# Node features transposed and edges laid out by the host, and the first 36 edge tiles gathered from x itself

**Trace summary.** How to read it: one execution, slowest core, us unless ns; L and a number is a source line. 1 busy time by engine, 2 the same in 40 slices (tenths; PEclk the granted TensorE clock), 3 DMA queues, 4 the chain that set the end, 5 groups by cost and what they waited for, 6 DMA issues and landing times. The chain is left out here.

```text
span 4000.2 us, 63254 instructions
## 1 busy us (share of the span) xinstructions
PE 3284.7 (82%) x15396; PEld 2214.4 (55%) x15396; DVE 2850.4 (71%) x8139; ACT 1361.9 (34%) x2122; POOL 2974.9 (74%) x3141
## 2 busy tenths in 40 slices
PE   7888878888888888887888888888888787888887
PEld 6555555555555555555555555555555555555554
DVE  5766666777777777777777777777777767777776
ACT  3333333333333333333333333333333333333332
POOL 3777777777777777777777777777777777777775
PEclk8888888888878888888888887888887888788787
DMA  7222222222222222222222222222222222222221
GB/s 221 60 59 59 59 59 63 63 63 63 61 63 63 63 63 63 61 63 62 63 63 63 62 62 63 63 63 63 63 61 63 62 63 62 63 62 62 62 63 54
DMA packets 250512, 263.75 MB, mean 66 GB/s; under 512 B 106968, under 2 KB 200354, under 8 KB 250354
## 3 DMA queue, kind: packets, MB, share of 16 engines
q0 software_dynamic: 100000, 205.00, 18.3%
q1 hardware_dynamic: 137568, 52.01, 5.1%
q10 hardware_dynamic: 12914, 6.40, 0.5%
HBM read 241.29 MB, written 28.21 MB: 67 GB/s over the span
## 5 line engine op out<-in xcount | busy, mean ns | idle before, releaser
L547 POOL DMA_INDIRECT rows<-projected,idx x3125 | 2970.3, 951 | 986.3 <-issue 930.7
L686 PE MATMUL win_ps<-msg,one_hot 128*64 128x256 f32 x6250 | 938.4, 424 | 546.8 <-DVE msg L1104 545.7
L858 ACT ACTIVATE h<-hid_ps,bias 128x448 f32<-128x448 f32 x896 | 568.3, 634 | 1448.7 <-PE hid_ps L649 884.1
L670 PE MATMUL w_ps<-w_diag,h 128*128 128x256 f32 x3136 | 988.7, 447 | 0.0
L686 PEld LDWEIGHTS win_ps<-msg,one_hot 128*64 128x64 f32 x6250 | 404.4, 144 | 984.7 <-DVE msg L1104 642.0
L1091 DVE TENSOR_TENSOR dot<-rows,unit_ps 128x384 f32<-128x384 f32 x784 | 431.2, 550 | 561.2 <-DMA rows<-projected,idx 561.0
L670 PEld LDWEIGHTS w_ps<-w_diag,h 128*128 128x128 f32 x3136 | 724.5, 231 | 126.3 <-issue 24.0
L1095 DVE TENSOR_TENSOR msg<-w_ps,rows 128x256 f32<-128x256 f32 x784 | 329.3, 420 | 230.2 <-PE w_ps L670 224.8
L1098 DVE TENSOR_REDUCE dot_sum<-dot 128x128 f32<-128x384 f32 x784 | 457.0, 583 | 0.0
L649 PE MATMUL hid_ps<-emb,w_groups 128*128 128x224 f32 x1792 | 433.0, 391 | 9.9 <-issue 9.3
L1100 DVE TENSOR_TENSOR msg<-w_ps,rows 128x384 f32<-128x384 f32 x784 | 429.3, 548 | 0.0
(11 more groups left out here) (124 smaller groups left out, 2720.4 us busy)
## 6 DMA issues: line engine op xcount, KB each, us to landing
rows<-projected,idx POOLq DMA_INDIRECT x3125, 2.5
old_sum<-node_sum SPq DMA_DIRECT2D x112, 64.0 KB
node_sum<-new_sum SPq DMA_DIRECT2D x112, 64.0 KB
ln_in<-node_sum SPq DMA_DIRECT2D x98, 64.0 KB, 1.9
node_sum<-in_x SPq DMA_DIRECT2D x1, 6250.0 KB, 23.3
out_nodes<-ln_out SPq DMA_DIRECT2D x97, 64.0 KB
x_ring<-in_x ACTq DMA_DIRECT2D x24, 256.0 KB, 4.0
projected<-proj SPq DMA_DIRECT2D x24, 256.0 KB, 4.2
```

Source lines behind the costliest of these rows:

```text
L547: pool.indirect_dma_start(rows[b][g][:, v - g * GT, :], None, table[:, :], bass.IndirectOffsetOnAxis(ap=idx[b][:, v:v + 1], axis=0))\
L670: last = nc.tensor.matmul(bank[:, 2 * P * j:2 * P * (j + 1)], h2[b][:, t * P:(t + 1) * P], w2_diag[:, :], start=False, stop=j == GT // 2 - 1)
L686: last = nc.tensor.matmul(win_ps[s * WINDOW:(s + 1) * WINDOW, 0:MSG], one_hot[b][:, v, :], msg[g][:, v - g * GT, 0:MSG], start=v < 2, stop ...
L858: nc.scalar.activation(to[:, i * HCOL:(i + 1) * HCOL], hid_ps[n % 2][:, 0:HCOL], ACT.Silu, bias=bias01[:, layer:layer + 1]).then_inc(hid_c ...
```

**Old kernel.**

| | before |
|---|---|
| median of 3 runs | 4000.67 us (3997.2 to 4003.77) |
| the profiled execution | 4002.03 us, span 4000.2 us |
| TensorE busy | 3284.7 us (82%) |
| VectorE busy | 2850.4 us (71%) |
| ScalarE busy | 1361.9 us (34%) |
| GpSimd busy | 2974.9 us (74%) |
| granted TensorE clock, mean | 0.834 |
| GpSimd, 3,125 indirect gathers (L547) | 2970.3 us busy, mean 951 ns |

**Reference program.**

```python
xs = s @ W_up0 / 32 ** 0.5                       # per node, scalars
xv = einsum('nmc,mk->nkc', v, W_up1) / 32 ** 0.5 # per node, vectors
Y1 = sqrt(3) * edge_vec / (norm(edge_vec) + 1e-12)
h = silu(radial_embedding(edge_length) @ mlp_w0 + mlp_b0)
h = silu(h @ mlp_w1 + mlp_b1)
w = (h @ mlp_w2 + mlp_b2).reshape(-1, 4, 32)     # per edge
ss, vv = xs[senders], xv[senders]                # gather
m0 = w[:, 0] * ss
m1 = w[:, 1][:, :, None] * ss[:, :, None] * Y1[:, None, :]
m2 = w[:, 2][:, :, None] * vv
m3 = w[:, 3] * (einsum('emc,ec->em', vv, Y1) / sqrt(3))
msg_s = segment_sum([m0, m3], receivers); msg_v = segment_sum([m1, m2], receivers)
x = layernorm(x + [msg_s @ W_out0, msg_v @ W_out1] / 8 / 16)
```

**Modification.** The host hands over x transposed by feature (`x_cols`, 98 tiles of 128 columns, padded), the source indices by lane for all chunks (`src_cols`), the receivers, vectors and first receivers of a chunk as one row per lane (`edge_pack`), the lengths by 16 groups, and one array with all constants. Transposes of x and of the edge rows on TensorE are gone, and so are the constants made by GpSimd. The table is filled in another order of rows (`by_part`: partition p holds 98 rows that follow each other). The first nine groups of four tiles (`RAW`) are gathered from x; each is then transposed on TensorE, copied by VectorE, projected and copied back over its rows by ScalarE. All later tiles gather from the table, and GpSimd waits for the table ahead of the first of them. The edge arithmetic on VectorE works on 28 columns per lane instead of 128, and the ramp 0..127 is kept in PSUM.

```diff
+CONSTS = {}
+for _name, _width in (("wup_raw", P), ("ident", P), ("group_rep", P), ("iota", P), ("pcol", 1), ("minus_center", 1),
+                      ("trash", 1), ("window_lane", 1), ("w0_raw", 16 * HID),
+                      ("w1_diag", P), ("w2_diag", 2 * P), ("b2", P), ("wout_raw", 2 * P), ("wout_scale", 2),
+                      ("earlier", P), ("ones", P), ("b2_mask", 3), ("bias01", 2)):
...
-        table = nc.dram_tensor("projected", (NODES, FEAT), F32).ap()
+        table = nc.dram_tensor("projected", (NODE_TILES * P, FEAT), F32).ap()
...
+        def is_raw(at, g):
+
+            return at is not None and at * GROUPS + g < RAW
...
+            def load_edges(k, b, at):
+                c = 2 * k + b
+                if from_chunk(at, 2):
+                    sp.wait_ge(gathered[b][GROUPS - 1], 16 * GT * k)
+                sp.dma_start(idx[b][:, :], src_cols[:, bass.ds(c * V, V)]).then_inc(idx_loaded[b], 16)
...
+            load_edges(0, 0, 0)
+            sp.dma_start(const[:, FIRST_CONST:ALL_CONST], consts[:, FIRST_CONST:ALL_CONST]).then_inc(const_loaded, 16)
+            load_edges(0, 1, 1)
+            by_part = table.rearrange("(p t) f -> p t f", p=P)
+            for g in range(NODE_GROUPS):
+                n = min(NG, NODE_TILES - g * NG)
                 sp.wait_ge(proj_copied, g + 1)
-                where = table[bass.ds(g * NG * P, NG * P), :].rearrange("(t p) f -> p t f", p=P)
-                sp.dma_start(where, proj[:, ring, :].rearrange("p (t f) -> p t f", f=P))\
-                  .then_inc(proj_saved[ring], 16)
...
+                sp.dma_start(by_part[:, g * NG:g * NG + n, :],
+                             proj[:, g % RING, 0:n * P].rearrange("p (t f) -> p t f", f=P))\
+                  .then_inc(proj_saved[g % RING], 16)
...
+            def table_written():
+
+                for ring in range(RING):
+                    pool.wait_ge(proj_saved[ring], 16 * len(range(ring, NODE_GROUPS, RING)))
...
-                pool.wait_ge(idx_ready, c + 1)
+                pool.wait_ge(idx_loaded[b], 16 * (k + 1))
                 for g in range(GROUPS):
                     if from_chunk(at, 2):
                         pool.wait_ge(msg_ready, GROUPS * (c - 2) + g + 1)
 
 
                         pool.sem_inc(rows_free, 1)
+                    if at is not None and at * GROUPS + g == RAW:
+                        table_written()
                     for v in group_tiles(at, g):
-                        pool.indirect_dma_start(rows[b][g][:, v - g * GT, :], None, table[:, :],
-                                                bass.IndirectOffsetOnAxis(ap=idx[b][:, v:v + 1], axis=0))\
+                        col = v % 2 * T + v // 2
+                        pool.indirect_dma_start(rows[b][g][:, v - g * GT, :], None,
+                                                x[:, :] if is_raw(at, g) else table[:, :],
+                                                bass.IndirectOffsetOnAxis(ap=idx[b][:, col:col + 1], axis=0))\
...
+            def turn_raw(n):
+
+                b, g = divmod(n, GROUPS)
+                pe.wait_ge(gathered[b][g], 16 * GT)
+                if n >= 1:
+                    pe.wait_ge(raw_copied, n)
+                for i in range(GT):
+                    last = nc.tensor.transpose(win_ps[:, i * P:(i + 1) * P], rows[b][g][:, i, :],
+                                               constant("ident"))
+                last.then_inc(raw_turned, 1)
+
+            def project_raw(n):
+
+                pe.wait_ge(raw_copied, n + 1)
+                if n >= 1:
+                    pe.wait_ge(raw_ready, n)
+                for i in range(GT):
+                    last = nc.tensor.matmul(upd_ps[:, i * P:(i + 1) * P], raw_T[:, n % 2, i * P:(i + 1) * P],
+                                            wup[:, :], start=True, stop=True)
+                last.then_inc(raw_projected, 1)
...
+            pe.wait_ge(const_step, WUP)
+            for g in range(NODE_GROUPS):
+                project_nodes(g)
+                if g == 1:
+                    spread_lengths(0, 0, 0)
+                if g >= 6 and (g - 6) % 3 == 0:
+                    turn_raw((g - 6) // 3)
+                if g >= 7 and (g - 7) % 3 == 0:
+                    project_raw((g - 7) // 3)
...
+            act.dma_start(const[:, 0:FIRST_CONST], consts[:, 0:FIRST_CONST]).then_inc(first_loaded, 16)
+            for i in range(XPARTS):
+                cols = slice(i * XPART * P, (i + 1) * XPART * P)
+                act.dma_start(xT[:, cols], x_cols[:, cols]).then_inc(x_loaded[i], 16)
...
+            def copy_raw(n):
+
+                b, g = divmod(n, GROUPS)
+                act.wait_ge(raw_projected, n + 1)
+                nc.scalar.activation(rows[b][g][:, :, :].rearrange("p v f -> p (v f)"), upd_ps[:, :], ACT.Copy)\
+                  .then_inc(raw_ready, 1)
...
+            def copy_turned(n):
+
+                dve.wait_ge(raw_turned, n + 1)
+                if n >= 2:
+                    dve.wait_ge(raw_projected, n - 1)
+                nc.vector.tensor_copy(raw_T[:, n % 2, :], win_ps[:, :]).then_inc(raw_copied, 1)
...
+                dve.wait_ge(pack_loaded[b], 16 * (k + 1))
+                nc.vector.tensor_copy(chunk_start[b][:, :], packed(b, "base0")).then_inc(start_known, 1)
+                nc.vector.tensor_tensor(by_pair(rel[:, :]), by_tile(packed(b, "dst")), spread(packed(b, "base"), 2, T),
+                                        ALU.subtract).then_inc(left_step, 1)
+                nc.vector.tensor_scalar(by_pair(chunk_rel[:, :]), by_tile(packed(b, "dst")), packed(b, "base0"), None,
+                                        ALU.subtract).then_inc(left_step, 1)
+                nc.vector.tensor_scalar(by_pair(above_trash[:, :]), by_tile(packed(b, "dst")), constant("trash"), None,
+                                        ALU.subtract).then_inc(left_step, 1)
+                nc.vector.scalar_tensor_tensor(window_node[b][:, :], packed(b, "own_base"), constant("window_lane"),
+                                               packed(b, "base0"), ALU.add, ALU.subtract).then_inc(edge_scalars, 1)
...
-                nc.vector.tensor_tensor(one_hot[b][:, :, :], spread(iota_f[:, 0:WINDOW], 1, V),
-                                        spread(row_ps[:, V:2 * V], 2, WINDOW), ALU.is_equal)\
+                nc.vector.tensor_tensor(one_hot[b][:, :, :], spread(iota_ps[:, 0:WINDOW], 1, V),
+                                        spread(rel[:, :], 2, WINDOW), ALU.is_equal)\
...
+                if is_raw(at, g):
+                    dve.wait_ge(raw_ready, n + 1)
+                else:
+                    dve.wait_ge(gathered[b][g], 16 * GT * k + 16 * len(group_tiles(at, g)))
```

More of the change, by code:

```diff
@@ L40 @@
 TAIL = NODE_TILES - EARLY
-assert V % GT == 0 and GT % 2 == 0 and CHUNKS % 2 == 0 and NODE_GROUPS % RING == 0 and LAG % 2 == 0
+PACK = V + 3 * V + 3
+CONSTS = {}
[3 more added lines that the diff above has]
+                      ("earlier", P), ("ones", P), ("b2_mask", 3), ("bias01", 2)):
+    CONSTS[_name] = (sum(w for _, w in CONSTS.values()), _width)
+FIRST_CONST = CONSTS["w0_raw"][0]
+ALL_CONST = sum(w for _, w in CONSTS.values())
+assert (NODE_GROUPS - 1 - 6) // 3 == GROUPS - 1 and V % GT == 0 and GT % 2 == 0 and CHUNKS % 2 == 0 and LAG % 2 == 0 and NODE_TILES == XPARTS * XPART
 def spread(ap, axis, n):
@@ L205, in build @@
         unit_ps = ps("unit_ps")
+        first_loaded = sem("first_loaded")
         const_loaded = sem("const_loaded")
-        const_pool = sem("const_pool")
         const_step = sem("const_step")
-        x_loaded = [sem(f"x_loaded{i}") for i in range(RING)]
+        x_loaded = [sem(f"x_loaded{i}") for i in range(XPARTS)]
         sums_started = sem("sums_started")
[L213 to L217, removed]
         proj_ready = sem("proj_ready")
@@ L220, in build @@
         proj_saved = [sem(f"proj_saved{i}") for i in range(RING)]
-        rows_loaded = [sem(f"rows_loaded{b}") for b in range(2)]
-        rows_ready = sem("rows_ready")
+        raw_turned = sem("raw_turned")
+        raw_copied = sem("raw_copied")
+        raw_projected = sem("raw_projected")
+        raw_ready = sem("raw_ready")
+        idx_loaded = [sem(f"idx_loaded{b}") for b in range(2)]
+        pack_loaded = [sem(f"pack_loaded{b}") for b in range(2)]
+        lengths_loaded = [sem(f"lengths_loaded{b}") for b in range(2)]
+        lengths_spread = sem("lengths_spread")
         edge_scalars = sem("edge_scalars")
@@ L358, in load_rows @@
[L358 to L364, removed]
@@ L388, in _ @@
[L388 to L397, removed]
@@ L398, in _ @@
-            for s in range(2):
-                with nc.allow_non_contiguous_dma(reason="biases"):
-                    const(bias01[s * HID:(s + 1) * HID, 0:1], mlp_b0.rearrange("(p a) -> p a", a=1))
-                    const(bias01[s * HID:(s + 1) * HID, 1:2], mlp_b1.rearrange("(p a) -> p a", a=1))
-            save_group(2, 2)
```

(192 more changed lines are left out.)

391 lines of the change are left out of this document (113 added, 278 removed).

**After the run.** The edit saved 1.6% of the run time.

The changed kernel takes 3934.3 us (median of 4 runs, 3933.49 to 3938.54); the kernel before took 3998.93 us in the same comparison (3995.73 to 4003.77). The ratio is 0.984, 95% interval 0.9822 to 0.9857: 1.6% faster. The profiled execution took 3938.54 us, with a span of 3936.6 us and a mean granted TensorE clock of 0.831; it is the longest of the four by 4 us.

What follows compares the result with a forecast made beforehand. GpSimd's gathers were taken to bound the kernel: 5 (start) + 3922.4 (gathers) + 1 (wait) + 22.2 (end) = 3950.6 us, less 2 to 5 for pitch, predicted 3948 us, range 3936 to 3958.

Steps and rivals of the forecast that it cites:

- The kernel is paced by GpSimd's gathers: On GpSimd: 3,125 indirect gathers issued one behind another set the time, 3922.4 us in all, 1.255 us each; other engines follow.
- The early start: At the kernel's start: the first 36 gathers read x, needing only loaded indices, and start at 5 us instead of 55.54.
- the wait for the table: On GpSimd, after the 36 gathers from x end at 50 us: 1 us allowed until the projected table is ready.
- 16.5 MB at the bandwidth of the old phase: In the start-up: table load and store, gathered rows and constants at 340 GB/s take 49 us; table ready at 50 to 53.
- the pitch of the gathers: Time per gather on GpSimd, 1.255 us before: slightly less as VectorE's wide copies go, taking off 2 to 5 us.
- buy nothing by themselves: On VectorE, TensorE and the loads: shorter edge preparation, removed transposes and fewer loads gain nothing; only the gathers' start counts.
- The sum: Whole kernel: start 5, gathers 3922.4, wait 1 and end 22.2 us make 3950.6 us, before the small pitch gain.
- the end: Behind the last gather: a chain through VectorE, TensorE and the last stores, 22.2 us, left alone by the change.

**Why the prediction was right in its direction and too small.**

**The kernel is paced by GpSimd's gathers: right.** Behind the start-up they run without a real wait before and after the change, and TensorE's and VectorE's busy time fell by about 210 us (an estimate, since the trace of the changed kernel lacks some matmul records) and 132 us while the span fell by 64. With eight more operations of VectorE in each chunk of the changed kernel, one input of each in PSUM, 1.67 us in a chunk, the kernel took no longer (3936.06 against 3934.3 us), as they left the gathers alone.

**The early start: right, the main cause.** The first 36 edge tiles are gathered from x and need not wait for the projected table. The forecast put the first gather at 5 us, against 55.54 before; it came at 3.33. It allowed 1 us for the wait for the table; 4.67 us beyond the usual gap were spent there, and 1.1 us more on the second chunk's indices. Together that is 52.2 - 5.8 = 46.4 us of the 63.6 us between the spans. The table was forecast for 50 to 53 us, and the first gather from it started at 53.56, but this agreement is partly luck. The reason I gave, 16.5 MB at the bandwidth of the old phase, holds only for the first 25 us, at about 400 GB/s rather than 340; from 30 to 50 us the DMA queues are busy 0.71 to 0.80 of the time, and TensorE is the one that is busy 5.00 of 5.00 us. With all gathers put back on the table and the new layout kept, the kernel took 3972.86 us, with the first gather at 47.43 us: of the early start, the layout alone gives 8.1 us and the gathers from x the rest, 38.3 us with the waits taken off.

**The step that failed: the pitch of the gathers.** The forecast said that "a little less pitch, as VectorE's wide copies go, takes off 2 to 5 us". It took off 16.4 us, and that put the time, 3934.3 us, below the range of 3936 to 3958. With it fell a premise, by which the shorter edge preparation on VectorE, the transposes that go and the fewer loads "buy nothing by themselves. Only the start of the gathers counts." Cutting VectorE's window check in the kernel before to 28 of 128 columns, with the start left where it was, saved about 20 us. The sum was 3950.6 and the span 3936.6: the start came out 1.7 us shorter, the waits 4.8 us longer, the end 0.7 us shorter, and the pitch 16.4 us shorter, 14.0 in all. The size could have been read beforehand. The page of the profile gave a mean of 951 ns for a gather while the timeline showed 0.94 us in a steady stretch, and seven or more nanoseconds, 3,125 times, are over 20 us. A group's mean above its usual value can mean that a few instances are far longer, and here 33 gathers of up to 1.63 us made 18.5 us of it.

**What drew them out** was not copies, as the forecast had it, but VectorE's operations that take both inputs from SBUF, when several follow without a pause. In the kernel before, three of them (the start of the check for edges outside their window) cover 0.7 us in every chunk, and 33 gathers that started close to them ended late by just the time to the first pause; 18 others that started as close did not. With the check on 28 of 128 columns, and all else as before, the kernel took 3980.92 us (ratio 0.9953) and no gather was over 1.2 us. With all 128 columns and pauses between the three operations it took 3989.33 us (0.9971), and the longest gather went from 1.63 to 1.23 us. With eight such operations of 128 columns added to each chunk of the changed kernel it took 4051.05 us and 110 gathers were over 1.2 us; with one operand of each in PSUM, 3936.06 us. The change made the check 28 columns wide, put semaphore waits between its operations, and took the second input from one of them; what each counts for in the changed kernel was not taken apart. In the kernel before, the width alone took what gathers lose over 0.945 us from 20.6 to 1.3 us, and the pauses alone to 9.5.

The Trainium skill, "SBUF — State Buffer", section "Who interferes with whom", states that a VectorE instruction with two SBUF inputs contends with a GpSimd instruction that reads SBUF, and that one with at most one SBUF input, outside the 2-port performance modes, does not. The counts here agree: 110 long gathers with both inputs of the eight products in SBUF, and with one of them in PSUM a single one, in the start-up. The same section says that a `tensor_tensor` was seen not to stall DMA; for the indirect gathers here, which read their indices from SBUF, the run with eight of them in each chunk shows that it does, by up to 1.6 us, and the measurement decides.

**Left open.** With all gathers on the table the changed kernel's came 1.2489 us apart, in the changed kernel itself 1.2499: 3.3 us in all, whose cause no run here shows. It need not be the gathers from x: the changed kernel with eight more operations that read PSUM has them too, and its gathers came 1.2487 us apart, with the waits taken off. The profiled execution of the changed kernel, from which the 16.4 us are read, is also the longest of its four, by 4 us. The end behind the last gather varied between 19.4 and 22.3 us over the kernels, without a pattern that I can name.

**What to carry to other kernels.**

Where one engine issues the same instruction thousands of times and everything else follows it, look first at two numbers: when its first instance starts, and what its mean is above its usual value. To start it early, let the first instances use raw data and do the missing step afterwards, on engines that the pace does not hang on. And keep VectorE's operations with both inputs in SBUF short, broken by waits, or with one operand in PSUM, while GpSimd issues indirect gathers: VectorE's own time may be free, and its hold on the gathers is not.

**What the runs showed of the hardware that I had not expected.**

- A gather caught by a run of VectorE operations with both inputs in SBUF is, as a rule, not let in between two of them but only at the run's end. Against eight products that took 1.70 us together it lasted 2.45 us, 1.51 over its 0.94: it started 0.09 us behind the start of the first and got through about when the last one ended. Exceptions are few: one gather of the kernel before was let in between the first and the second of the three operations. A pause of 0.04 us, made by a semaphore wait on VectorE's own result, was enough to let it in: 1.22 us instead of 1.62 in the same position.
- A gather appears to be sensitive only near its start. All 33 long gathers of the kernel before fit a turn that comes about 0.13 us after the start, within 0.01 us (for the one of 1.62 us, 728.10 + 0.13 + 0.68 = 728.91, the end of the third operation), and that of 2.45 us fits it too (774.88 + 0.13 + 1.51 = 776.52, where the eight products end at 776.49). But 18 gathers that started 0.05 to 0.06 us ahead of the first of the three operations were not drawn out, which the turn at 0.13 us does not account for. That the index read is what waits there is an inference; no run separates it.
- The chunks repeat in step with the gathers (28 x 1.249 = 35.0 us), so VectorE's run falls on the same point of a gather again and again. The long gathers of the kernel before come 70 us apart over long stretches, every second chunk, and fit that. How many of them a kernel has thus depends on how its chunks happen to fall against its gathers.
